# Eight groups of the node stream run in rounds of their own behind the edges

## What was changed

Eight rounds (3, 9, 15, 21, 27, 33, 39, 45) take one group instead of two. The eight groups left over run in four rounds behind round 48, with two groups and no quad each. Lookups of slots are spread over all steps up to the last (before: four a step up to step 43). The reads of the first four quads of sums are issued ahead of the store of group 96. Tiles of the last stage lie in other buffers, so that they don't collide with the late groups, and its first output product waits for the last group.

```diff
+LATE = 8
+ROUNDS = QUADS + LATE // 2
+LIGHT = tuple(QUADS * (2 * i + 1) // (2 * LATE) for i in range(LATE))
+LOOK_QUADS = QUADS - 1
...
+        def groups_in(r):
+            return 1 if r in LIGHT else 2
+        def first_group(r):
+            return 2 * r - sum(1 for q in LIGHT if q < r)
+        def has_bank(r, n):
+            return n < 4 * groups_in(r)
...
-        f_exp_rows = xs[:, 0, :, :].rearrange("p a f -> p (a f)").rearrange("p (s k e) -> p s k e", s=2, k=KC)
+        f_exp_rows = edge_a
...
-            for q in range(QUADS):
-                for h in range(2):
-                    g = 2 * q + h
+            for r in range(ROUNDS):
+                for g in range(first_group(r), first_group(r + 1)):
+                    if g == GROUPS - HS:
+                        sp.wait_ge(added, 16 * TILES)
+                        for q in range(4):
+                            load_sums(q)
                     sp.wait_ge(part_summed, 4 * (g + 1))
...
+            def looks_by(q):
+                return AHEAD * JT + (TILES - AHEAD * JT) * min(q, LOOK_QUADS) // LOOK_QUADS
...
             for q in range(QUADS):
                 gathers = range(gathers_by(q), gathers_by(q + 1))
+                looks = range(looks_by(q), looks_by(q + 1))
                 for w in range(2):
                     add_rows(q, w)
                     for t in gathers[2 * w:2 * w + 2]:
                         gather(t)
-                    if q + AHEAD < QUADS:
-                        look((q + AHEAD) * JT + 2 * w)
-                        look((q + AHEAD) * JT + 2 * w + 1)
+                    for t in looks[2 * w:2 * w + 2]:
+                        look(t)
...
                 if q:
                     pe.wait_ge(f_rows, q)
+                else:
+                    pe.wait_ge(part_summed, 4 * GROUPS)
...
-            for q in range(QUADS):
-                more = q + 1 < QUADS
+            for r in range(ROUNDS):
+                more, wide = r + 1 < ROUNDS, r + 1 < ROUNDS and groups_in(r + 1) == 2
...
+                if wide:
+                    stream_stats(r + 1, 1, 0)
+                if has_bank(r, 4):
+                    combine(r, 4)
...
+                if 1 <= r <= QUADS:
+                    find_rows(r - 1)
```

More of the change, by code:

```diff
@@ L66, in build @@
         xg = sb("xg", [P, XG, JT, F])
-        h_rows = sb("h_rows", [P, JT, F])
+        edge_a = sb("edge_a", [P, 2, KC, QE])
+        edge_b = sb("edge_b", [P, 2, JT, F])
+        h_t, soft = edge_a[:, 0], edge_a[:, 1]
+        h_rows, proj = edge_b[:, 0], edge_b[:, 1]
         attr = sb("attr", [P, 2, QE // 2])
-        h_t = sb("h_t", [P, KC, QE])
-        soft = sb("soft", [P, KC, QE])
-        proj = sb("proj", [P, JT, F])
         msg = sb("msg", [P, 2, JT, F])
@@ L78, in build @@
         f_out_rows = xg
-        f_exp_rows = xs[:, 0, :, :].rearrange("p a f -> p (a f)").rearrange("p (s k e) -> p s k e", s=2, k=KC)
-        f_sums_t = hs[:, 0, :, :].rearrange("p a f -> p (a f)").rearrange("p (s k e) -> p s k e", s=2, k=KC)
-        f_soft_rows = xs[:, 1, :, :].rearrange("p a f -> p (a f)").rearrange("p (s k e) -> p s k e", s=2, k=KC)
+        f_exp_rows = edge_a
+        f_sums_t = msg[:, :, :, :].rearrange("p s j f -> p s (j f)").rearrange("p s (k e) -> p s k e", k=KC)
+        f_soft_rows = edge_b[:, :, :, :].rearrange("p s j f -> p s (j f)").rearrange("p s (k e) -> p s k e", k=KC)
         w_in_s = sb("w_in_s", [P, KC, F])
@@ L252, in by_span @@
             return tile.rearrange("p (s a) f -> p s (a f)", s=SPANS)
+        def groups_in(r):
[4 more added lines that the diff above has]
+            return n < 4 * groups_in(r)
+        assert first_group(ROUNDS) == GROUPS
         @block.sync
@@ L297, in _, with load_sums @@
                          slots_i[:, :, :].rearrange("p k c -> p (k c)")).then_inc(table_stored, 16)
-            for q in range(QUADS):
-                for h in range(2):
-                    g = 2 * q + h
+            def load_sums(q):
+                if q >= 4:
+                    sp.wait_ge(f_transposed, q - 3)
+                    sp.wait_ge(out_idx_made, q - 3)
+                sp.dma_start(sum_rows[:, q % 4], sums[q * QE:(q + 1) * QE, :].rearrange("(p j) f -> p j f", j=JT)
+                             ).then_inc(sum_loaded[q % 4], 16)
+            for r in range(ROUNDS):
[4 more added lines that the diff above has]
+                            load_sums(q)
                     sp.wait_ge(part_summed, 4 * (g + 1))
@@ L307, in _ @@
                         load_x(g + XS)
[L308 to L313, removed]
-            for q in range(QUADS):
[L315 to L319, removed]
+                    if g == first_group(r) and r + 2 < QUADS:
+                        sp.wait_ge(filt1_done, r + 1)
+                        load_attr(r + 2)
+            for q in range(4, QUADS):
+                load_sums(q)
         @block.gpsimd
@@ L432, in norm_stream @@
             def norm_stream(q, n):
-                g, k = 2 * q + n // 4, n % KC
-                part = 8 * q + n
+                g, k = first_group(q) + n // 4, n % KC
+                part = 4 * g + n % 4
                 if n == 0:
@@ L487, in _ @@
             seed(0)
[L488 to L508, removed]
+            for r in range(ROUNDS):
+                if 1 <= r <= QUADS:
+                    copy_proj(r - 1)
+                norm_stream(r, 0)
+                norm_stream(r, 1)
+                if r < QUADS:
+                    norm_edges(r)
+                norm_stream(r, 2)
+                norm_stream(r, 3)
+                if r < QUADS:
+                    first_exp(r)
+                if has_bank(r, 4):
+                    norm_stream(r, 4)
+                if r < QUADS:
+                    copy_edges(r)
+                if has_bank(r, 5):
+                    norm_stream(r, 5)
+                if r < QUADS:
+                    first_log(r)
+                if has_bank(r, 6):
+                    norm_stream(r, 6)
+                if r + 1 < ROUNDS:
+                    seed(r + 1)
+                if has_bank(r, 7):
+                    norm_stream(r, 7)
+                if 1 <= r <= QUADS:
+                    keep_rows(r - 1)
             def f_copy(q):
@@ L597, in add_lone @@
             def add_lone(q, n):
-                pe.wait_ge(stream_normed, 8 * q + n + 1)
+                pe.wait_ge(stream_normed, 4 * first_group(q) + n + 1)
                 pe.matmul(ps_u[:, n % KC], all_ones[:, :], flat(lone_parts[:, :, :]), start=False, stop=True,
@@ L662, in merge @@
                           ).then_inc(merged, 1)
[L664 to L689, removed]
+            for r in range(ROUNDS + 1):
+                if 1 <= r <= QUADS:
+                    project(r - 1)
+                if r and has_bank(r - 1, 6):
+                    add_lone(r - 1, 6)
+                if 1 <= r <= QUADS:
+                    turn_row(r - 1)
+                if r and has_bank(r - 1, 7):
+                    add_lone(r - 1, 7)
+                if 1 <= r <= QUADS:
+                    filter_2(r - 1)
+                if r < ROUNDS:
+                    add_lone(r, 0)
+                    add_lone(r, 1)
+                if r < QUADS:
+                    filter_1(r)
+                if r < ROUNDS:
+                    add_lone(r, 2)
+                if r < QUADS:
+                    turn_edges(r)
+                if r < ROUNDS:
+                    add_lone(r, 3)
+                if 1 <= r <= QUADS:
+                    merge(r - 1, 0)
+                if r < ROUNDS and has_bank(r, 4):
+                    add_lone(r, 4)
+                if 1 <= r <= QUADS:
+                    merge(r - 1, 1)
+                if r < ROUNDS and has_bank(r, 5):
+                    add_lone(r, 5)
             def f_turn(q):
@@ L755, in stream_stats @@
             def stream_stats(q, h, half):
-                g = 2 * q + h
+                g = first_group(q) + h
                 dve.wait_ge(x_loaded[g % XS], 16 * (g // XS + 1))
@@ L765, in edge_stats @@
                 for j in range(JT):
-                    dve.bn_stats(stats[:, q % 2, 2 * GA + j], xg[:, q % XG, j])
+                    ins = dve.bn_stats(stats[:, q % 2, 2 * GA + j], xg[:, q % XG, j])
+                if groups_in(q) == 1:
+                    ins.then_inc(stats_made, 1)
             def small_done(q, n):
@@ L928, in combine @@
             def combine(q, n):
-                g, a = 2 * q + n // 4, 2 * (n % 4)
+                g, a = first_group(q) + n // 4, 2 * (n % 4)
                 if n % 4 == 0 and g >= HS:
                     dve.wait_ge(out_stored[g % HS], 16 * (g // HS))
-                dve.wait_ge(lone_added, 8 * q + n + 1)
+                dve.wait_ge(lone_added, 4 * g + n % 4 + 1)
                 dve.tensor_tensor(flat(hs[:, g % HS, a:a + 2]), ps_u[:, n % KC], flat(xs[:, g % XS, a:a + 2]), ALU.add
@@ L946, in soft_max @@
                 ins.then_inc(soft_ready, 1)
-            for q in range(QUADS):
-                more = q + 1 < QUADS
```

(52 more changed lines are left out.)

## What the kernel has to compute

```python
h = relu(layernorm(x))
def block(x, rbf, dist_cut, idx_i, idx_j):        # x is h here; idx_i = src, idx_j = dst
    ssp = lambda v: softplus(v) - log(2)
    Wij = (ssp(rbf @ Wf1 + bf1) @ Wf2 + bf2) * dist_cut
    x_ij = (x @ W_in2f)[idx_j] * Wij
    m = segment_sum(x_ij, idx_i, num_segments=100000)
    return x + ssp(m @ Wo1 + bo1) @ Wo2 + bo2
return x + block(h, edge_attr_64, edge_weight1, src, dst)
```

## The kernel as it stood

| | us |
|---|---|
| median of 3 executions | 1415.18 (1409.41 to 1415.19) |
| the profiled execution, its own time | 1419.41 |
| its span | 1417.6 |
| VectorE (DVE) busy | 1129.3 |
| TensorE (PE) busy | 1212.3 |
| ScalarE (ACT) busy | 942.7 |
| GpSimd (POOL) busy | 1033.5 |

### Its profile

The page is one execution under the profiler, slowest core; times in us unless marked ns, Lnnn a source line. Parts: engine busy times, 40 slices in busy tenths (PEclk is TensorE's granted clock), DMA queues, the critical chain, the costliest instruction groups (busy, mean ns, idle before and its releaser), DMA issues.

```text
span 1417.6 us, 19088 instructions
## 1 busy us (share of the span) xinstructions
PE 1212.3 (86%) x5554; PEld 831.5 (59%) x5619; DVE 1129.3 (80%) x3428; ACT 942.7 (66%) x1865; POOL 1033.5 (73%) x804
## 2 busy tenths in 40 slices
PE   7868888888888888888888888885599999999993
PEld 2224666666666666666666666663366767676672
DVE  7998999999999999999999999993145455454542
ACT  0004999989999999999899999994243434344340
POOL 7713577877787777887778877854178888888886
PEclk9988999999999999999999999998699999999997
DMA  9997899999999999999999999995478777777775
GB/s 309 368 352 232 283 307 304 307 294 310 304 296 307 303 298 299 312 309 307 297 305 303 313 307 308 306 271 112 107 124 142 132 143 131 145 135 138 142 103 56
DMA packets 168873, 348.04 MB, mean 246 GB/s; under 512 B 20960, under 2 KB 105920, under 8 KB 168768
## 3 DMA queue, kind: packets, MB, share of 16 engines
q1 hardware_dynamic: 96640, 268.78, 55.2%
q0 software_dynamic: 72128, 78.02, 34.0%
HBM read 163.21 MB, written 183.53 MB: 245 GB/s over the span
## 4 chain that ended last, share of the span: by engine, by line
POOL 32%; DVE 29%; issue 20%; DMA 12%; PE 3%; ACT 2%; SPq 0%; POOLq 0%; DVEq 0%; ACTq 0%
POOL out_rows L403 19%; DMA segment_sums<-row_now,add_idx 8%; DVE stats L759 7%; DVE hs L933 6%; POOL segment_sums L374 5%; POOL look_now L364 4%; DMA xs<-in_x 4%; POOL xg L357 4%; DVE high_hot L813 3%; DVE low_hot L812 2%; DVE stats L766 2%; DVE soft L943 2%; DVE msg L925 2%; DVE equal L902 1%; DVE soft L938 1%
## 5 line engine op out<-in xcount | busy, mean ns | idle before, releaser
L444 ACT ACTIVATE ps_u<-xs,shift,rstd 128x256 f32<-128x256 f32 x784 | 406.2, 564 | 72.6 <-PE ps_u L594 47.3
L374 POOL DMA_INDIRECT segment_sums<-row_now,add_idx x196 | 314.6, 1605 | 116.6 <-issue 55.8
L403 POOL DMA_INDIRECT out_rows<-xg,out_idx x196 | 315.7, 1611 | 92.7 <-issue 64.3
L759 DVE BATCH_NORM_STATS2 stats<-xs 128x6 f32<-128x256 f32 x784 | 269.5, 413 | 7.5 <-DMA xs<-in_x 7.1
L364 POOL DMA_INDIRECT look_now<-slot_table,look_idx x196 | 192.7, 983 | 106.0 <-issue 52.1
L933 DVE TENSOR_TENSOR hs<-ps_u,xs 128x512 f32<-128x512 f32 x392 | 259.0, 682 | 9.4 <-PE ps_u L599 9.3
L357 POOL DMA_INDIRECT xg<-in_x,dst_i x196 | 204.7, 1044 | 59.6 <-issue 58.4
L1012 DVE TENSOR_SCALAR xs<-xs 128x1024 f32<-128x1024 f32 x49 | 35.9, 732 | 198.3 <-ACT xs L523 198.3
L627 PE MATMUL ps_f<-wf_s,soft 128*128 128x256 f32 x784 | 182.3, 386 | 0.0
L717 PE MATMUL ps_u<-wo_s,xs 128*128 128x256 f32 x784 | 179.1, 382 | 2.4 <-DVE xg L1029 2.4
L607 PE MATMUL ps_h<-w_in_s,h_t 128*128 128x256 f32 x784 | 179.9, 383 | 0.0
(11 more groups left out here) (131 smaller groups left out, 1948.4 us busy)
## 6 DMA issues: line engine op xcount, KB each, us to landing
xs<-in_x SPq DMA_DIRECT2D x98, 1024.0 KB
out_rows<-hs SPq DMA_DIRECT2D x98, 1024.0 KB
segment_sums<-zeros SPq DMA_DIRECT2D x5, 5280.0 KB, 43.7
row_now<-segment_sums SPq DMA_DIRECT2D x49, 528.0 KB, 3.9
attr<-in_attr_t SPq DMA_DIRECT2D x49, 128.0 KB
xg<-in_x,dst_i POOLq DMA_INDIRECT x196, 5.8
look_now<-slot_table,look_idx POOLq DMA_INDIRECT x196
segment_sums<-row_now,add_idx POOLq DMA_INDIRECT x196
```

The lines of the kernel that those rows point to most:

```text
L374: pool.indirect_dma_start(sums[:, :], at(add_idx[:, q % RN, j:j + 1]), row_now[:, q % RN, j], None, compute_op=ALU.add).then_inc(added, 16)
L403: pool.indirect_dma_start(out[:, :], at(out_idx[:, q % 4, j:j + 1]), f_out_rows[:, q % 4, j], None, compute_op=ALU.add).then_inc(out_added ...
L444: ins = act.activation(ps_u[:, k, bass.ts(i, F)], xs[:, g % XS, a], ACT.Relu, bias=shift[:, q % 2, c:c + 1], scale=rstd[:, q % 2, c:c + 1])
L759: ins = dve.bn_stats(stats[:, q % 2, h * GA + a], xs[:, g % XS, a])
```

## Expected

VectorE and GpSimd, both full in the edge stage, were taken to bound the first scatter of the last stage: 914 + 63 + 36 + 17 = 1030 against 1029 before, no change; forecast 1415 us, range 1399 to 1430.

## On the chip

The edit cost 6.8% of the run time.

The kernel became slower: 1525.9 us in the median of four executions (1506.56, 1513.45, 1538.35, 1569.53) against 1413.95 before. The ratio, 1.0679 with a 95% interval of 1.0623 to 1.0735, rests on the two fastest, because the other two ran more than 1.5% above the fastest and count as a slower state. The profile is of the execution that took 1513.45 us; its span is 1511.7 against 1417.6.

A forecast was written before the change was run, and what follows sets the result against it.

The forecast's parts named there:

- GpSimd issues about 15 lookups fewer before quad 44, so quad 44 starts at 914 us.: Edge stage, GpSimd: about 15 lookups fewer at 0.94 + 0.30 us each move the adds of quad 44 from 933.57 to 914.
- the 19 us: GpSimd before quad 44: time of about 15 lookups taken out, some of it coming back as waits for an add to land.
- Eight groups less relieve VectorE by 42 us, which brings little because GpSimd cannot follow.: Edge stage, VectorE: eight groups at 2.7 + 2.5 = 5.2 us each go, 42 us in all, with little gain alone.
- From quad 44 to the index of the last quad, 63 us at VectorE's pace.: End of the edge stage: four steps at VectorE's pace from quad 44 to the index of quad 48, 63 us.
- Late rounds of 36 us behind that index, then 17 us to the first scatter.: Behind quad 48's index: late rounds of about 12, 12, 9 and 3 us; then TensorE's way to the last stage's first scatter.
- Sum.: First scatter of the last stage: 914 + 63 + 36 + 17 = 1030 us, against 1029 before, so no change.
- The prediction's frame: Last stage: GpSimd issues scatters without waiting from the first one on, so only moving that scatter from 1028.95 us counts.
- Slower if the lookups taken out are given back as landing waits, and the late rounds then stand on the path: 1427.: Edge stage: quad 44 stays near 925, all late rounds lie on the path, 1427 us; chance of slower 0.29.

## Afterwards

### Why the prediction was wrong

**The main cause.** In the edge stage of the kernel before, VectorE and GpSimd went at nearly the same pace, 17.25 and 17.36 us a step between quads 32 and 44. In that order the bulk transfers of a group (a store and a load of 1 MB each) went out behind a pair of GpSimd's adds, in 82 of 84 pairs 2.5 to 7 us after the first add. The eight light rounds, spread through the stage, gave VectorE slack. It drew ahead of the adds, from 5.6 us at quad 2 to 21 at quad 21, and its stores moved against them. From quad 27 on it was stopped again and again by the lookups, which only GpSimd delivers and which were now issued later, and between quads 32 and 44 the store went out within 2.5 us of a pair's first add in 21 of 24 pairs. Such adds landed late: after 6.8 to 9.7 us (chain from 720 to 920 us) instead of 4.3 to 5.8, and GpSimd, which issues in program order, waited for them. A pair with the store near its first add took 10.62 us to the next, the others 8.72 or less, as before (8.76). The DMA engines stood nearly still for 1 to 3 us between bursts, and GpSimd's step rose from 17.36 to 21.33 us between quads 32 and 44.

That the collision with the stores is what costs is shown by cutting them. With each store cut to a quarter, and all else of the change kept, the step was 18.03 us, and quad 44 started at 920.0 us instead of 977.6, level with the kernel before under the same cut (922.3). Of the 94 us by which the first scatter of the last stage came later, 40 remained against that control; about 54 hang on the stores. That the light rounds start it is shown by two comparisons. With the lookups spread but no late groups and no light rounds, quad 44 started at 924.0 us instead of 977.6. With the lookups as before, moving the light rounds to the end brought the time from 1456.25 to 1498.37 us down to 1422.55 and 1439.33.

The Trainium skill, in "DMA: Bandwidth & Descriptors", section "Queues, rings and completion order", says that each DMA engine takes turns, packet by packet, between the queues that have work. By that rule the delay is one of sharing and not of standing behind the whole bulk. No run here shows the turns: the traces show that adds which start together with 2 MB of bulk land later, 6.8 to 9.7 us instead of 4.3 to 5.8, and either way of queueing would do that.

**Point by point.**

- *"GpSimd issues about 15 lookups fewer before quad 44, so quad 44 starts at 914 us."* This is the step that failed: it started at 977.6. I priced the lookups that go, at prices that held (0.95 us and a gap of 0.30), took the rest of GpSimd's step as fixed, and put a collision of bulk and adds at nothing. Until quad 32 the change gained 3.7 us (721.6 against 725.3). Then the landing time of the adds, which I had named only as something that gives back part of the 19 us, became the largest term: 12 steps of 4.0 us more, 48 us. Spread lookups without late groups did bring nearly what I had counted, 15.7 us by quad 38, before VectorE ran into them; at quad 44 9.5 us of it were left.
- *"Eight groups less relieve VectorE by 42 us, which brings little because GpSimd cannot follow."* Right that it brings little, wrong that it is harmless. From quad 2 to 26, with four light rounds, the indices came 404.6 us apart instead of 417.1, so a light round saved 3.1 us and not 5.2; and the lead of VectorE that it made was what broke the order of the transfers. (A group has eight statistics, not the 16 I wrote; 2.7 us is the price of eight, so the sum of 5.2 stands.)
- *"From quad 44 to the index of the last quad, 63 us at VectorE's pace."* 80.3 us: the steps went at the pace of lookups that VectorE waited for, about 20 us each. With the spread lookups alone in the kernel before, the same end cost what the spread had won, and the time was 1% higher.
- *"Late rounds of 36 us behind that index, then 17 us to the first scatter."* 42.6 and 22.5 us. The structure was right: TensorE's first turn of the last stage stood behind the late rounds, at 1100.46 us, though the last add had been issued at 1071.4. Both were mis-sized. The chain through the late rounds holds a load that landed after 7.21 us. The way from that first turn to the first scatter had taken 22.1 us in the kernel before already (1006.89 to 1028.95), so that the change did not lengthen it: my 17 was 5 us short of the trace I had.
- *Sum.* 977.6 + 80.3 + 42.6 + 22.5 = 1123.0, the first scatter as measured. The prediction's frame, that the change is worth what it moves this scatter, held to 0.1 us: what follows took 388.8 us and 388.7 before. Of the 93 us of error 64 are in quad 44, 17 in the steps behind it, 12 in the last two terms.
- *"Slower if the lookups taken out are given back as landing waits, and the late rounds then stand on the path: 1427."* The direction was right and the bound far too small, because I let the waits give back only what had been won. Nothing in the sum let two engines that wait for each other be slower than either alone.

**What stays open.** With the lookups as before and the light rounds spread, the kernel lost too (1456.25 to 1498.37 us). There VectorE was first stopped at 711.7 us, by the four buffers of summed rows, but adds landed late from quad 3 on, mostly where its stores had drifted to them (10.84 us from a pair with the store near to the next, 9.07 with the store later). So a stop is not needed for the loss, only a VectorE that runs ahead of GpSimd; what the stops add to it is not separated. Why the order of stores and adds holds in one execution and drifts in another is not settled; the executions of that kernel lie 42 us apart. I tried to put the bulk behind the adds by holding each store until the pair beside it had landed; that released both together instead and took 1546.9 us, so that a lasting good order was not produced in the change. The 40 us that remain with the stores cut all arise behind quad 44 and were not taken apart by a run.

### What to carry to other kernels

When two engines run at the same pace and each feeds transfers to the same DMA engines, an instruction taken from one of them is not simply saved: ask when its transfers will now start, and which small latency-bound transfer they will meet. Relief for an engine that cannot finish sooner only made it run ahead here, into the next wait on its partner, where the transfers of both were released at once. If work must leave a balanced stage, try to take it from its end: with the light rounds last the steps ahead of them kept their pace, and the whole came out 1% above the time before, within an interval that includes no change (0.9961 to 1.0244). It was no gain either.

### What the runs showed of the hardware

- The landing of a 128-row add to DRAM depended on what started beside it: 4.3 to 5.8 us in the chain of the kernel before between 720 and 920 us, 6.8 to 9.7 in the change in the same stretch. With a store of 1 MB issued from 2 us ahead of a pair's first add to 2.5 us behind it, the next pair came after 10.62 us, with the store later after 8.72 (the change), and with a store of 256 KB at the same place after 9.22.
- The kernel with the fuller DMA engines was the faster one. Their share fell from 1.01 to 0.89 between 600 and 750 us, and from 1.00 to 0.74 in the next 100, and the step grew.
- TensorE's granted clock fell with it: 1.00 of full in the kernel before, 0.81 in the change between 750 and 850 us, where TensorE was busy 73.83 of 100 us. A mean of 0.81 lies between the two levels (2.4 and 1.2 GHz). The chain from 720 to 920 us holds no piece of TensorE.
